# Letting half a unit's value matmuls stand in front of a piece of side work in an attention kernel

**Profiler page.** The page is one execution under the profiler, slowest core; times in us unless marked ns, Lnnn a source line. Parts: engine busy times, 40 slices in busy tenths (PEclk is TensorE's granted clock), DMA queues, the critical chain, the costliest instruction groups (busy, mean ns, idle before and its releaser), DMA issues. The chain is left out here.

```text
span 2790.1 us, 53158 instructions; the slowest of 8 cores (2768.3 to 2790.1 us)
## 1 busy us (share of the span) xinstructions
PE 2448.7 (88%) x17032; PEld 1133.1 (41%) x17032; DVE 983.5 (35%) x2279; ACT 2268.7 (81%) x1964; POOL 407.0 (15%) x405
## 2 busy tenths in 40 slices
PE   5888888999999999999999989998999888855777
PEld 2333333444343434343444444444444445432333
DVE  3562423242434233424333323332333200015663
ACT  3437867989898989898999999999999999974444
POOL 1120111010011011101110011101110000015653
PEclk9999989999999999999999999999999999986999
DMA  7965476322332233113332442233223100022211
GB/s 199 265 198 116 111 166 152 103 100 80 125 84 100 80 114 96 62 69 107 101 124 80 137 99 92 83 130 84 92 86 116 35 5 5 5 66 93 91 61 61
DMA packets 79211, 277.19 MB, mean 99 GB/s; under 512 B 24564, under 2 KB 26868, under 8 KB 57718
## 3 DMA queue, kind: packets, MB, share of 16 engines
q1 hardware_dynamic: 48246, 223.26, 23.1%
q0 software_dynamic: 30720, 50.54, 9.8%
HBM read 256.80 MB, written 46.34 MB: 109 GB/s over the span
## 5 line engine op out<-in xcount | busy, mean ns | idle before, releaser
L986 ACT ACTIVATE pt_sb<-ps_s,mhat_sb 128x1024 bf16<-128x1024 f32 (+1 forms) x1643 | 2058.5, 1325 | 216.7 <-PE ps_s L837 213.7
L854 PE MATMUL ps_x<-pt_sb,v_sb 64*65 64x512 bf16 x4096 | 1160.0, 382 | 5.0 <-DVE ctxT L1007 4.0
L854 PE MATMUL ps_y<-pt_sb,v_sb 64*65 64x512 bf16 x4096 | 1159.9, 382 | 4.1 <-DVE ctxT L1007 4.0
L837 PE MATMUL ps_s<-qd,kd 64*128 64x512 bf16 x4096 | 948.3, 377 | 139.9 <-ACT pt_sb L986 136.7
L837 PEld LDWEIGHTS ps_s<-qd,kd 64*128 64x128 bf16 x4096 | 338.3, 94 | 533.2 <-issue 331.1
L854 PEld LDWEIGHTS ps_x<-pt_sb,v_sb 64*65 64x65 bf16 x4096 | 397.8, 107 | 209.8 <-issue 105.8
L854 PEld LDWEIGHTS ps_y<-pt_sb,v_sb 64*65 64x65 bf16 x4096 | 397.7, 107 | 197.6 <-issue 100.9
L791 POOL TENSOR_TENSOR ksq<-kpre 128x512 bf16<-128x512 bf16 x112 | 115.6, 1037 | 1305.6 <-PE ps_j L906 660.1
L1029 DVE TENSOR_SCALAR kpre<-ps_j,bk_sb 128x512 bf16<-128x512 f32 x112 | 84.0, 750 | 553.4 <-PE ps_j L879 553.4
L879 PE MATMUL ps_j<-xb,wk_sb 128*128 128x512 bf16 x896 | 235.5, 386 | 41.1 <-DMA xb<-x_t 31.4
L1005 DVE COPY ctxT<-ps_x 65x512 f32<-65x512 f32 x64 | 43.9, 686 | 383.3 <-PE ps_x L854 246.5
(11 more groups left out here) (143 smaller groups left out, 1555.2 us busy)
## 6 DMA issues: line engine op xcount, KB each, us to landing
xb<-xT_spill SPq DMA_DIRECT2D x96, 1024.0 KB, 5.6
xf<-x_t SPq DMA_DIRECT2D x32, 1024.0 KB, 10.5
cs_sb<-cs SPq DMA_DIRECT2D x128, 256.0 KB, 2.8
xb<-x_t POOLq DMA_DIRECT2D x16, 1024.0 KB, 12.9
xT_spill<-xb SPq DMA_DIRECT2D x16, 1024.0 KB, 7.9
v_sb<-v_spill SPq DMA_DIRECT2D x6, 2080.0 KB, 8.7
v_spill<-vsb POOLq DMA_DIRECT2D x16, 520.0 KB, 5.5
ctx_spill<-ctxn POOLq DMA_DIRECT2D x32, 256.0 KB, 2.8
```

Source lines behind the costliest of these rows:

```text
L837: pe.matmul(ps_s[:, bank * 512:(bank + 1) * 512], kd[hp % 2][h][row:row + 64, (w // 2) * 128:(w // 2 + 1) * 128], qd[hp % 2][h][row:row + ...
L854: r = pe.matmul((ps_x, ps_y)[half][0:65, :], v4[half * 64:half * 64 + 64, hp % 2, v_at(c), h * 65:h * 65 + 65], pt_sb[half * 64:half * 64 ...
L986: act.activation(pt_sb[:, (u % 15) * 512:(u % 15 + k) * 512], ps_s[:, (u % 5) * 512:(u % 5 + k) * 512], AF.Exp, bias=mhat_sb[:, hp:hp + 1] ...
```

**Starting point.**

| | before |
|---|---|
| time, median of 3 runs | 2802.31 us (2791.27 to 2836.94) |
| profiled execution | 2791.92 us, span of its slowest core 2790.1 us |
| TensorE (PE) busy | 2448.7 us, 88% |
| ScalarE (ACT) busy | 2268.7 us, 81% |
| VectorE (DVE) busy | 983.5 us, 35% |
| spans of the 8 cores | 2768.3 to 2790.1 us |
| mean granted TensorE clock | 0.969 to 0.973 |

**Task.**

```python
q, k, v = x @ Wq + bq, x @ Wk + bk, x @ Wv + bv        # 16 heads of 64
q, k = rope(q), rope(k)
probs = softmax(q @ k.T / sqrt(64))                    # 8192 x 8192 for each head
x = layernorm(x + probs @ v)
xx = concat([0, x[:-1]])                               # the token before
xr, xk = mu_r * x + (1 - mu_r) * xx, mu_k * x + (1 - mu_k) * xx
r, k = sigmoid(xr @ W_r.T), xk @ W_k.T
x = layernorm(x + r * (relu(k) ** 2 @ W_v.T))
```

**Patch.** The function for a unit's values is split into one that makes a single half. The loop counts the half-row matmuls since the last piece of side work. If a piece is to be placed, values are due in this group and the count is odd, the first half due goes in front of the piece and the rest behind it. Nothing else is changed: the same matmuls are made, and accumulated into the same tiles.

```diff
-            def values(u, last):
+            def value_half(u, half):
                 hp, seg, w = u // UPH, u // KC, u % KC
                 h, sl = seg % 2, u % 15
                 c = 4 * (w // 4) + (w // 2) % 2 + 2 * (w % 2)
                 pe.wait_ge(b_exp, GROUP_OF[u] + 1)
...
-                for half in (1 - last, last):
-                    r = pe.matmul((ps_x, ps_y)[half][0:65, :],
...
+                r = pe.matmul((ps_x, ps_y)[half][0:65, :],
...
+            halves = 0
             for g, (u, k) in enumerate(GROUPS):
                 for m in range(u, u + k):
                     scores(m)
+                    halves += 1
+
+                last = (u + k - 1) % 2
+                due = [(v, half) for v in VALUES[g] for half in (1 - last, last)]
                 if slot_of(g) is not None and slot_of(g)[1] in PLAN[u // UPH]:
+                    if due and halves % 2 == 1:
+                        value_half(*due.pop(0))
+                    halves = 0
                     hp, t = slot_of(g)
...
-                for v in VALUES[g]:
-                    values(v, (u + k - 1) % 2)
+                for v, half in due:
+                    value_half(v, half)
+                    halves += 1
             for v in VALUES[len(GROUPS)]:
-                values(v, (NU - 1) % 2)
+                for half in range(2):
+                    value_half(v, half)
```

More of the change, by code:

```diff
@@ L851, in values @@
                         pe.wait_ge(b_vin[hp % 2], 16 * (hp // 2))
-                for half in (1 - last, last):
-                    r = pe.matmul((ps_x, ps_y)[half][0:65, :],
[L855 to L860, removed]
+                r = pe.matmul((ps_x, ps_y)[half][0:65, :],
+                              v4[half * 64:half * 64 + 64, hp % 2, v_at(c), h * 65:h * 65 + 65],
+                              pt_sb[half * 64:half * 64 + 64, sl * 512:(sl + 1) * 512],
+                              start=(w == 0), stop=(w == KC - 1))
+                if w == KC - 1:
+                    r.then_inc(b_ctx, 1)
             juse = 0
```

**Forecast.** The prediction took phase B as paced by TensorE and ScalarE together. About 29 us in the first four pairs of heads plus 9 in the next three gave 38 to 45 us saved: 2758 us, range 2738 to 2785.

**Effect.** The edit cost 0.76% of the run time.

The changed kernel is slower: 2812.42 us median of 7 runs (lowest 2810.48) against 2796.24 us for the kernel before (7 runs, lowest 2790.16). The ratio is 1.0076, 95% interval 1.0055 to 1.0096. A time 38 to 45 us shorter had been forecast. That is 0.8% slower, a difference clear of the noise though under 2%. Runs over 1.5% above the fastest of their kernel (2836.94 and 3013.8 us before, 2991.13 us after) are slow runs, as when one die has a lower clock, and are not in the ratio.

A forecast was written before the change was run, and what follows sets the result against it.

The forecast's parts named there:

- the front half waits for nothing new: At the half placed ahead of a piece: no new wait, since the scores ahead already needed the same exponential; no cost.
- the new order was to save at most: TensorE over 591 pieces: one slot saved in two pieces, 0.107 us for each piece, at most 63 us.
- TensorE's side of the order: Between pieces: the last score gets a partner at every second piece; two runs of 15 halves take 15 slots, not 16.
- 29 in the first four pairs of heads: First four pairs of heads: TensorE sets the pace; 0.107 x 320 = 34 us, less some 5 in the first pair.
- 9 in the next three: Next three pairs of heads: 45 full-sized pieces each, some 14 us at most, two thirds taken as ScalarE is busier.
- the number of pieces: First four pairs of heads: about 80 full-sized pieces each, 320 in all, each saving 0.107 us.
- The other side as it was put: Segment starts: front half waits for VectorE to empty the sums; 64 at about 1 us, near 2830 us; slower by over 2% 0.03.

**Why the prediction was wrong.**

**The main cause.** The forecast was 2758 us (2738 to 2785), 38 to 45 us less than before; the changed kernel took 2812.42 us against 2796.24, ratio 1.0076. The change is two things, and the forecast saw one. It alters the order of half-row matmuls, which alone makes the kernel faster: with the new order and the waits of a unit made once, as before, the kernel took 2773.87 us, ratio 0.9914. And it moves the semaphore waits into the function for half a unit, so TensorE makes 13,256 waits instead of 9,091; with that alone, in the old order, the kernel took 2834.74 us, ratio 1.0146. By the ratios the order takes off 24 us and the waits add 41 to 45 us, which together is the slower time that was measured. The cost of the waits is the main cause, and it is shown from both sides, by taking them out and by adding them alone. The forecast gave 0.78 to a time within 2% of the one before, and the time did fall there, but by luck: it is what a foreseen gain and an unforeseen loss leave, and it lies on the other side.

**The step that failed.** The forecast said that the front half waits for nothing new, because the scores ahead of it already needed the same exponential, and so it put the waits at nothing. Next to no time is spent waiting there (the values stood 4.4 us behind exponentials in all), but the waits are not free. A wait that is met at once still takes its time in TensorE's queue. In stretches behind a stall the two halves of a pair then start 0.126 us apart, and the pair takes 0.252 us instead of 0.215. Over attention the intervals of two halves (those under 0.30 us) have a mean of 0.2327 us instead of 0.2215. For 6,144 pairs that makes an estimated 0.0112 x 6,144 = 69 us of TensorE, as much as the new order was to save at most (63 us). Of these 69 us 41 to 45 reach the end; that the rest falls where ScalarE sets the pace is likely, but not shown.

The loss does not fall everywhere. Take two neighbouring slots that both hold a full-sized piece of side work (four matmuls on all 128 rows). In the second to fourth pair of heads such pieces start 2.812 us apart in the kernel before, and still 2.812 us apart with the waits alone added in the old order: behind such a piece the halves start in pairs again. Those three pairs of heads became 15 us longer all the same, nearly all of it in the stretches that begin or end at a shorter piece or an empty slot.

**Why a wait hurts a pair.** The weight loads tell: they cover 1324.6 us instead of 1133.1 with the same count and about the same mean, so loads that used to lie over each other now follow each other. The Trainium skill, "TensorEngine Tiling (Array Packing)", Key Properties, says that different tiles can load weights and multiply in parallel. The trace of the kernel before agrees, with two halves starting at the same 1699.86 us. Below are weight loads (PEld) of values behind a stall: the kernel before, the kernel after, and the one with both of a unit's waits ahead of its first half.

```profile
907.74 0.10 PEld L854 LDWEIGHTS ps_x<-pt_sb,v_sb 64*65 64x65 bf16 x1
907.78 0.10 PEld L854 LDWEIGHTS ps_y<-pt_sb,v_sb 64*65 64x65 bf16 x1
907.87 0.10 PEld L854 LDWEIGHTS ps_x<-pt_sb,v_sb 64*65 64x65 bf16 x1
...
905.33 0.10 PEld L853 LDWEIGHTS ps_x<-pt_sb,v_sb 64*65 64x65 bf16 x1
905.46 0.10 PEld L853 LDWEIGHTS ps_y<-pt_sb,v_sb 64*65 64x65 bf16 x1
905.58 0.10 PEld L853 LDWEIGHTS ps_x<-pt_sb,v_sb 64*65 64x65 bf16 x1
...
908.75 0.10 PEld L858 LDWEIGHTS ps_x<-pt_sb,v_sb 64*65 64x65 bf16 x1 [0.17 <-issue]
908.78 0.10 PEld L858 LDWEIGHTS ps_y<-pt_sb,v_sb 64*65 64x65 bf16 x1
908.98 0.10 PEld L858 LDWEIGHTS ps_x<-pt_sb,v_sb 64*65 64x65 bf16 x1
```

From one pair to the next the queue takes 0.126 us with one wait a pair (907.74 to 907.87), which fits into the 0.215 us that the pair takes on the array. With two waits ahead of the pair it takes 0.232 us (908.75 to 908.98), with one ahead of each half 0.252 us (905.33 to 905.58): 0.017 and 0.037 us too much. The times follow: of the 1.6% that the further waits cost in the new order, about half remains when both of a unit's waits stand ahead of its pair (2797.56 us, ratio 1.0000), and with hardly any wait ahead of the values nothing is gained over one wait a pair (ratio 0.9929 against 0.9914).

**What was right.** TensorE's side of the order was read correctly. The even runs appear: of 591 runs of half-row matmuls between pieces 534 were odd before and 25 are after, by the loops that make the plan and by the traces. In the second to fourth pair of heads the distance of two neighbouring full-sized pieces goes from 2.812 us (15 halves between) to 2.599 (14 halves) and 2.815 (16) by turns, mean 2.707, with the waits made once: 0.105 us a piece, where 0.107 was forecast.

**What was too large.** The forecast put 38 to 45 us of this on the path, by 29 in the first four pairs of heads and 9 in the next three. The order alone shortened them by 20 and 6 us (5.2 + 4.0 + 4.4 + 6.3 and 3.6 + 1.9 + 0.6, one profiled execution each). One term was the number of pieces: 80 full-sized pieces a pair of heads were counted, but there are 76, and only 63 of them (69 in the first pair) stand in the slot right behind another. 63 x 0.105 = 6.6 us, still above the 4.0 to 6.3 measured in the second to fourth pair. There the stretches from one full-sized piece to the next saved 17 us in all, and the others together nothing (mean of six cores, from the start of a piece, or of the score where the slot is empty, to that in the next slot). In the fifth to seventh pair the stretches from a full-sized piece to the next one or to an empty slot saved 10 us, and the 51 from an empty slot to a full-sized piece took 4 us longer: behind an empty slot the change brings nothing.

**The other side as it was put.** The way to a slower time that was named, VectorE's emptying of the sums at the start of a segment, is there but small: the values' idle time behind it grew from 8.0 to 11.6 us (7.3 + 4.3), where the forecast had priced it at 64 segments of about 1 us. The right side was reached by another way.

**What to carry to other kernels.**

When a function is cut into smaller ones, look where its waits go: on an engine that is close to its limit a wait that never waits still takes queue time, and the page's instruction count beside an unchanged matmul count shows it at once. What counts is the queue's time for a pair of half-row matmuls against the array's. Here one wait ahead of the pair was hidden, two were not, in either place, and fewer than one was of no further use. Count as gain only cycles in which the engine is already behind; a slot saved where the engine has idle time is given back.

**What the runs showed of the hardware.**

- A semaphore wait is a record of 51 ns on TensorE's queue in all six traces, met or not. One ahead of each pair of half-row values costs nothing that shows (ratio 0.9914 with it, 0.9929 without), a second one 0.9% to 1.6% of the kernel's time.
- Half-row matmuls on different rows run in three rhythms: both at once every 0.215 us, staggered by 0.09 and 0.13 us, which is also 0.215 us for two, and evenly 0.126 us apart, 0.252 us for two. Long stretches of the last appear where a wait stands ahead of each half.
- Right behind a piece of four matmuls on all 128 rows the further waits cost nothing: such pieces in neighbouring slots start 2.812 us apart with them and without them.
- From the last half-row matmul to the first full-row one is 0.31 us (906.41 to 906.72 us in the kernel after), paired or not, instead of 0.215. The new order doesn't touch this. The Trainium skill, "TensorEngine Tiling (Array Packing)", Key Properties, says that a change of the tiling mode drains TensorE; the 0.1 us more in the trace agrees with that, though no run here shows that it is a drain.
